# Moving the summation of scan states from one unit to two units behind the scan

## The diff under test

In slot h TensorE now adds the states of unit h - 2 instead of h - 1, still right behind the drive of unit h + 2. The two blocks of `y` that finish are gated by VectorE in slots 1 and 3 of every 16 instead of 0 and 2. At the end of the program the sum of one more unit is left for behind the loop. Buffers, waits and fills (`PLAN`) are as they were.

```diff
@@ group of TensorE
                 for h in range(UNITS):
                     if not (last and h >= UNITS - 2):
                         multiply_drive(g, h + 2)
-                    if not first or h > 0:
-                        add_states(g, h - 1)
+                    if not first or h > 1:
+                        add_states(g, h - 2)
                     for what, begin, end in PLAN[h]:
...
             run_groups(pe, group)
             g = (GROUPS // 2, 0)
+            add_states(g, -2)
             add_states(g, -1)
             turn_gated(g, ("gtp", 6))
             turn_gated(g, ("gtp", 7))
@@ group of VectorE
-                    if h % 16 in (0, 2):
+                    if h % 16 in (1, 3):
                         k = h // 16 * 2 - 2 + h % 16 // 2
                         if h >= 16:
                             gate_y(g, k)
                         elif not first:
                             gate_y(before(g), k + K)
```

## The program it belongs to

```python
ada = jnp.einsum('bc,ec->be', jax.nn.silu(c), ada_w) + ada_b
shift, scale, gate = jnp.split(ada, 3, axis=1)
xn = _layernorm(x, ln_g, ln_b) * (1.0 + scale[:, None, :]) + shift[:, None, :]
x_in, z = jnp.split(jnp.einsum('bsd,ed->bse', xn, in_proj_w), 2, axis=-1)
u = silu(causal_depthwise_conv4(x_in, conv_w) + conv_b)
dt_r, B, C = jnp.split(jnp.einsum('bsd,ed->bse', u, x_proj_w), [64, 80], axis=-1)
dt = softplus(jnp.einsum('bsr,dr->bsd', dt_r, dt_proj_w) + dt_proj_b)
def step(h, inp):
    dA = jnp.exp(dt_t[:, :, None] * A)
    h = h * dA + (dt_t * u_t)[:, :, None] * B_t[:, None, :]
    y = jnp.einsum('bdn,bn->bd', h, C_t)
y = (scan(step) + u * D_param) * silu(z)
out = x + gate[:, None, :] * jnp.einsum('bsd,ed->bse', y, out_proj_w)
```

## Where the time went without the edit

| what | value |
|---|---|
| median of 3 runs | 8436.82 us (8429.5 to 8438.72) |
| profiled execution, its own time | 8433.9 us |
| its span | 8432.1 us |
| TensorE matmuls busy | 7459.6 us (88%) |
| VectorE busy | 6796.3 us (81%) |
| GpSimd busy | 6133.4 us (73%) |
| ScalarE busy | 4777.5 us (57%) |
| granted TensorE clock, mean | 0.958 |
| y additions of states (L595): busy, idle just before them | 2192.0 us, 101.8 us, of which 101.7 us on GpSimd's product |
| drive products (L577): busy, idle just before them | 2204.7 us, 117.3 us |
| convolution inputs (L478): busy, idle just before them | 1110.4 us, 536.2 us |

### Profiler output for the unedited kernel

The page is one execution under the profiler, slowest core; times in us unless marked ns, Lnnn a source line. Parts: engine busy times, 40 slices in busy tenths (PEclk is TensorE's granted clock), DMA queues, the critical chain, the costliest instruction groups (busy, mean ns, idle before and its releaser), DMA issues.

```text
span 8432.1 us, 104053 instructions
## 1 busy us (share of the span) xinstructions
PE 7459.6 (88%) x30928; PEld 4325.0 (51%) x30928; DVE 6796.3 (81%) x7622; ACT 4777.5 (57%) x7638; POOL 6133.4 (73%) x3547
## 2 busy tenths in 40 slices
PE   7889898888988889988899888998888988889888
PEld 4555555455554555555555555554555555555554
DVE  6878888778887778877888778887778887788877
ACT  4555555555555555555555555555555555555654
POOL 4777777777777777777777777777777777677776
PEclk9999999999999999999999999999999999999999
DMA  3333443334333334333343333433334433344333
GB/s 139 115 114 132 140 143 118 121 123 143 141 123 116 132 131 146 127 124 121 133 141 137 122 118 128 143 133 126 115 130 140 143 118 121 123 143 140 124 122 120
DMA packets 493300, 1089.38 MB, mean 129 GB/s; under 512 B 30018, under 2 KB 293186, under 8 KB 427139
## 3 DMA queue, kind: packets, MB, share of 16 engines
q1 hardware_dynamic: 492674, 1081.95, 36.8%
HBM read 1045.93 MB, written 35.91 MB: 128 GB/s over the span
## 4 chain that ended last, share of the span: by engine, by line
PE 49%; issue 19%; DVE 12%; POOL 11%; ACT 9%; ACTq 0%; DVEq 0%; POOLq 0%; DMA 0%; SPq 0%
PE drive L577 12%; PE y L595 12%; PE bank L555 10%; DVE hbuf L944 8%; PE bank L494 7%; POOL hbuf L1067 6%; PE bank L478 5%; POOL u_mem L1119 3%; ACT dec L677 2%; DVE u_mem L902 2%; POOL v L1075 1%; PE bank L521 1%; ACT xnt L723 1%; DVE drive_v L932 1%; ACT L757 1%
## 5 line engine op out<-in xcount | busy, mean ns | idle before, releaser
L1067 POOL TENSOR_TENSOR hbuf<-hbuf,c_bc 128x1024 f32<-128x1024 f32 x2048 | 4825.2, 2363 | 2102.9 <-DVE hbuf L944 2100.8
L944 DVE TENSOR_TENSOR_SCAN hbuf<-dec,drive 128x512 f32<-128x512 f32 x2048 | 2485.4, 1214 | 1033.7 <-PE drive L577 529.3
L677 ACT ACTIVATE dec<-dt,a_neg 128x508 f32<-128x508 f32 x4096 | 2638.2, 712 | 606.2 <-DVE hbuf L944 589.0
L595 PEld LDWEIGHTS y<-ident,hbuf 128*128 128x128 f32 x16384 | 1974.0, 145 | 1107.9 <-issue 925.4
L944 DVE TENSOR_TENSOR_SCAN hbuf<-dec,drive_v 128x512 f32<-128x512 f32 x2048 | 2446.5, 1195 | 0.0
L577 PE MATMUL drive<-bd,vt 128*128 128x512 f32 x4096 | 2204.7, 621 | 117.3 <-DVE hbuf L944 111.9
L595 PE MATMUL y<-ident,hbuf 128*128 128x128 f32 x16384 | 2192.0, 278 | 101.8 <-POOL hbuf L1067 101.7
L478 PE MATMUL bank<-xnt,w_conv 128*128 128x512 f32 x2048 | 1110.4, 656 | 536.2 <-ACT u_mem L747 331.0
L932 DVE TENSOR_TENSOR drive_v<-v_ps,b_bc 128x512 f32<-128x512 f32 x2048 | 1425.3, 696 | 109.9 <-issue 25.5
L577 PEld LDWEIGHTS drive<-bd,vt 128*128 128x128 f32 x4096 | 778.7, 197 | 1061.3 <-issue 788.9
L494 PE MATMUL bank<-wzo,xnt 128*128 128x512 f32 x2048 | 1002.2, 602 | 42.7 <-DVE dt L915 42.5
(11 more groups left out here) (80 smaller groups left out, 4739.9 us busy)
## 6 DMA issues: line engine op xcount, KB each, us to landing
c_bc<-bc_dram SPq DMA_DIRECT2D x512, 1024.0 KB, 4.7
b_bc<-bc_dram SPq DMA_DIRECT2D x512, 512.0 KB, 3.8
wzo<-in_in_proj_wt SPq DMA_DIRECT2D x62, 1024.0 KB, 6.6
wzo<-in_out_proj_wt SPq DMA_DIRECT2D x62, 1024.0 KB, 7.0
xs<-in_x SPq DMA_DIRECT2D x64, 512.0 KB, 3.8
gate_bc<-gate_rows_dram SPq DMA_DIRECT2D x128, 256.0 KB, 5.4
x_res<-in_x SPq DMA_DIRECT2D x128, 256.0 KB, 4.6
out<-x_res SPq DMA_DIRECT2D x128, 256.0 KB, 3.3
```

The source lines that it names most:

```text
L595: mm = pe.matmul(y[:, kb, 2 * b + j], hbuf[:, i % HRING, b, n], ident[:], start=False, stop=end, is_transpose=True)
L677: nc.scalar.activation(dec[:, c % 2, :, n, 1:T], seq(dt[:, k % 4])[:, :, 1:T], ACT.Exp, scale=a_neg[:, k, 4 * nq + n:4 * nq + n + 1]).then ...
L944: dve.tensor_tensor_scan(flat(hbuf[:, i % HRING, half]), flat(dec[:, c % 2, 2 * half + j]), flat(drive_v[:] if half else drive[:, j]), 0.0 ...
L1067: nc.gpsimd.tensor_tensor(hbuf[:, i % HRING], hbuf[:, i % HRING], c_bc[:, s % 2, :, j:SEQS:2].rearrange("p n b t -> p b n t"), ALU.mult).t ...
```

## Timing with the edit

The edit hardly moved the run time (-0.15%).

| | before | changed |
|---|---|---|
| median, 20 runs each | 8435.91 us | 8426.69 us |
| ratio, 95% interval | 1 | 0.9985 [0.9979, 0.9992] |
| profiled execution, its own time | 8433.9 us | 8434.86 us |
| granted TensorE clock, mean | 0.958 | 0.967 |

The changed kernel is 0.15% faster by the ratio, in which one execution of each kernel, far longer than its others (14900.4 and 8624.15 us), has no part. The medians differ by 9 us, and the interval of the ratio stands for 7 to 18 us. The profiled execution of it is one of its longer runs, so the two profiles are of equal length; they show where waits went, and the medians how much it came to.

The account below looks back on a forecast made before the run. No single engine bounds it: TensorE leads the first 100 us of a group, then it and VectorE wait by turns. -1.2 + 1.4 + 1.3 = +1.5 us a group, about +48 us: 8482 us, range 8390 to 8590 us.

Parts of the forecast that it names:

- The gain: Near each group's end, TensorE's 3.10 us wait for GpSimd goes; counted as VectorE's 1.19 us, about -1.2 us a group.
- The later turn of block 7: In slot 2 TensorE waits 1.9 us for the gate moved to slot 3, partly filling another wait: +1.4 us a group.
- The scan that starts a sum later: Where VectorE waits for the drive, scans start about 0.9 us later; counted 1.5 times, +1.3 us a group.
- the prediction's own case of the other side: All of the 3.10 us comes back, delayed scans are absorbed: -3.1 + 1.4 us a group, about 8382 us; chance faster 0.22.

## Afterwards

### Why the prediction was wrong

The prediction was 8482 us, 0.5% slower; measured were 8426.69 us, 0.15% faster (ratio 0.9985 [0.9979, 0.9992]).

The main cause of the outcome: at the end of every group TensorE no longer stands behind GpSimd, which makes v ahead of the product, and its clock no longer falls behind that wait, so the drive of unit 61 is in time. With the sums (TensorE's additions of a unit's states into `y`) put two units behind in slots 58 to 63 alone, the kernel was 36 us faster (8397.05 against 8433.17 us, 0.9959 [0.9945, 0.9972]). The change gets a quarter of it by the medians, 9 us, since the same delay elsewhere costs some of it: put into slots 31 to 56 alone it took 15 us more (1.0016 [1.0007, 1.0025]).

**The gain, predicted as 1.19 us a group or 38 us: the place and the size came out, the size in part by luck.** TensorE's wait was 3.10 us, but what VectorE lost by it was the measure, and 36 us came. Taking TensorE's whole wait, 3.1 us x 32 = 99 us, would have been wrong by far: VectorE had finished drives in hand. But the 1.19 us were read from one group. Over groups 3 to 30 VectorE's wait there was 1.69 us in the mean, 1.1 to 1.4 us in 18 of them and 2.5 us in 10; slot 60 won 1.77 us, and slots 5 to 7, where TensorE leads again, gave 0.54 us back. The prediction also left out how the wait reached VectorE. TensorE came out of it at the lower clock: in the group in the middle of the program the granted clock was 0.50 behind the wait (1.2 GHz) and 1.00 in the changed kernel, and from the sum to the next drive it took 3.69 us against 2.33 us. That difference of 1.36 us is more than the 1.19 us, so by this estimate the wait alone, at the full clock, would not have made the drive late in that group.

**The later turn of block 7, predicted as +1.4 us a group: this step failed.** The prediction said that TensorE's transposes of that block, whose gate moved from slot 2 to 3, would wait where TensorE leads, and that the wait would reach the end of the program. The wait occurs: the turn stood 2.32 us for its gate in one group of the changed kernel, 46.9 us in all. The Trainium skill, PSUM — Partial Sum Buffer, section "Engine vs sequencer instructions", says of TensorE that "MATMULs start and complete in program order"; the trace agrees: the drive behind the waiting turn, which began at 4024.62 us, started only at 4025.08 us. But the sum took a stall of the leading engine for lost time. With the gates moved alone the kernel took 8431.1 us against 8433.17 us (0.9998 [0.9989, 1.0007]) with a 1.76 us wait in place. VectorE had the next drives ready when TensorE stood, so it lost only 0.5 us, by slot 7, and its wait for a late drive ahead of unit 61 was shorter by the same 0.5 us in the mean (1.15 against 1.69 us, as the groups with 2.5 us were gone; why they were is open). That wait is what the sums then remove, so with them the later turn may cost: with the last two gates put back into slots 0 and 2 the changed kernel took 8414.96 us, but its interval (0.9980 [0.9971, 0.9989]) overlaps that of the change, and this stays open.

**The gates were booked as a cost alone: this was the second failure.** I had not asked what the old gates would do with later sums. With the sums two behind and all gates left, the kernel took 8440.16 us against 8435.78 (1.0006 [0.9997, 1.0015]): in slot 16 the gate stood 1.14 us for its sum, 70.7 us in all. Moving the gates is worth 14 us to the later sums (+4.4 us without, -9.2 us with it), not +1.4 us a group against them.

**The scan that starts a sum later, predicted as +1.3 us a group or 42 us: the mechanism was right, the size wrong.** What TensorE must have done before scan i can start is the same in both kernels: the drives through i, the sums through i - 4 and the fills of earlier slots; only the last sum now stands behind the fills and the drive instead of ahead of them. So while TensorE runs without a pause, no scan starts later. Only behind a stall of TensorE does it: before, the sum was done ahead of the stall, and now it stands behind it. The stall of 1.28 us for ScalarE's `xnt` in slot 12 is such a place. VectorE's scan of slot 15, first in the kernel before, then in the changed one:

```profile
4059.18 1.22 DVE L944 TENSOR_TENSOR_SCAN hbuf<-dec,drive 128x512 f32<-128x512 f32 x1 [0.72 <-PE drive L577]
```

```profile
4063.17 1.22 DVE L945 TENSOR_TENSOR_SCAN hbuf<-dec,drive 128x512 f32<-128x512 f32 x1 [1.67 <-PE y L595]
```

The wait grew by 0.95 us, about a sum, as predicted. But slot 22 gives 0.97 us back, where VectorE waits for ScalarE's softplus in any case. Its instruction there, before and then changed:

```profile
4089.61 0.69 DVE L915 SCALAR_TENSOR_TENSOR dt<-bank,dt 128x512 f32<-128x512 f32 x1 [1.63 <-ACT dt L691]
```

```profile
4092.66 0.69 DVE L916 SCALAR_TENSOR_TENSOR dt<-bank,dt 128x512 f32<-128x512 f32 x1 [0.66 <-ACT dt L692]
```

And in the convolution stretch about 0.5 us a group is left, 15 us in all with the later sums in slots 31 to 56 alone, not 42.

**The range, 8390 to 8590 us, held the time; the centre did not.** The range did not hold the prediction's own case of the other side, 8382 us. A result within 0.2% had been given a chance of 0.16, a slower kernel 0.62. Two costs were added up at their local size, as if each reached the end of the program. The parts measured alone (-36 for the end, -2 for the gates, +15 us for slots 31 to 56) sum to -23 us, near the -18 us of the changed kernel with the last two gates put back, and 14 us below the measured -9 us. That difference is no larger than the intervals of the parts (11 us to either side for the end alone, 8 us for the others). Whether there is one, and whether the later turn or the sums in the slots that no run took alone make it, was not settled.

**The mean clock does not explain the result, but the clock has a part in it.** The change ran at 0.967 against 0.958, but with the sums moved and all gates left the clock was the same 0.966 to 0.969 and the time 14 us longer, and the fastest run of all, with the sums moved at the end of the group alone, had 0.960 to 0.962. At the end of the group the fall of the clock added 1.36 us to the way from the sum to the drive, more than VectorE's wait of 1.19 us. How much of the 9 us the higher clock in the rest of the program gave is not shown.

### What to carry to other kernels

A new wait need not cost its length: here 52 us of new waits of TensorE changed the time by 2 us, within the noise. Before adding a local stall to a sum, follow it to the next wait of the engine that receives it, and see whether the change removes that wait too. Take the size of a wait from many groups, not from one, and look at the granted clock behind a stall. When work is moved later in an in-order queue, list what the queue must have done before the consumer starts: if the list is the same, it costs only behind a stall. And move the consumer of the last result by the same step, or its wait stalls everything behind it; if a delay helps in one stretch only, try it in that stretch only (here 36 us instead of 9).

### What the runs showed of the hardware

A wait of TensorE of 3.10 us cost more than itself in TensorE's time. In the stretch from 4245 to 4262 us, before and then after (us, busy of TensorE, its weight loads, VectorE, ScalarE and GpSimd, granted clock, DMA):

```profile
4245.00:4262.00 17.00, 12.98 (x55) 8.16 (x54) 15.53 (x17) 7.58 (x13) 16.33 (x10) 0.90 0.53 190
```

```profile
4245.00:4262.00 17.00, 16.08 (x77) 9.45 (x76) 16.65 (x18) 9.94 (x16) 15.87 (x8) 1.00 0.51 178
```

Before, the clock was at its lower level in part of the stretch, and the eight additions that followed took 1.97 us where those of the changed kernel took 1.04 us at the full 2.4 GHz. By an estimate from the mean clocks, the lower level (1.2 GHz) held over the program for about 2 x (1 - 0.958) x 8432 = 708 us before and 2 x (1 - 0.967) x 8433 = 557 us after. The Trainium skill, TensorE: Matmul & The Clock Gate, section "Why this matters for your kernels", asks for no long idle gaps between bursts of matmuls, lest the clock fall; the trace agrees, as the granted clock was 1.00 until 4254 us, in the last microsecond of the 3.10 us wait, and 0.50 from 4255 to 4257 us. I had not expected that some 150 us less at the lower level would go with only 9 us less time. In this stretch VectorE has little room: it is busy 15.53 of 17 us before and 16.65 after, and what it had to spare before was its wait for the late drive. The profiles do not show what the slower instructions cost in the other places.
